# A content-adaptive 3x3 highpass: the blend's strips from 8 rows of all channels to 16 rows of half the channels

## What was changed

A strip becomes 16 rows, and a unit of work one half of the channels of a strip, so that a unit holds as many bytes as a strip did. A block becomes 6 columns: 16 rows by 8 input columns are again 128 pixels, and the band has 18 rows x 6 columns. Four blocks make a group, 11 groups a unit, and both halves of a strip use the same bands, of which 13 are kept; the spreads run ahead of the multiplications by up to 10 steps. Coefficients have two buffers of 18 rows instead of four of 10. A unit's store is one transfer of 16 rows, issued behind the second row addition, where a strip had two transfers of 4 rows, the first ahead of that addition. GpSimd refines an image in six pieces instead of four, and takes four of their steps in each unit instead of three in each strip. The blend is written out in full on every engine, without the loop over 12 strips. Of the changed functions the diff shows the new text; their old text stands above.

```diff
--- before.py
+++ after.py
-ZC = 14
+ZC = 6
 IC = ZC + 2
 BLOCKS_W = -(-W // ZC)
-GROUP = 3
+GROUP = 4
 GROUPS = -(-BLOCKS_W // GROUP)
 GROUP_COLS = GROUP * ZC
-LAST_COLS = W - (GROUPS - 1) * GROUP_COLS
-SR = TILE_ROWS
+SR = 2 * TILE_ROWS
 OR = SR + 2
 STRIPS = H // SR
+HALVES = STRIPS * CH
+STRIP_STEPS = CH * GROUPS
+STEPS = STRIPS * STRIP_STEPS
 KW_PITCH = W
+KW_TAIL = 8
 PARTS = 3
 KW_PLANES = PARTS * KK
 KW_SPLIT = ((0, 16), (16, KW_PLANES))
 PAD = 16
-XW = PAD + CH * SR * W + PAD
+XW = PAD + CH * TILE_ROWS * W + PAD
 QUARTERS = 4
 Q = P // QUARTERS
 QROWS = SR // QUARTERS
+GS = P // Q
 OUT_BANKS = 4
 OUT_BUFS = 3
 RING = 4
-KW_BUFS = 4
-KW_AHEAD = KW_BUFS - 1
-LOOP_STRIPS = SLOTS * OUT_BUFS
-STORES_OF = [len(range(b, STRIPS, OUT_BUFS)) for b in range(OUT_BUFS)]
-IMAGE_GROUPS = STRIPS * GROUPS
-HALF_GROUPS = 3
-CARRIES = 2 * (STRIPS - 1)
-STORE_PARTS = 2
-CHUNK_COLS = [9 * ZC, W - 9 * ZC]
+BANDS = 13
+SPREAD_LEAD = 10
+KW_BUFS = 2
+HALF_GROUPS = 6
+STORE_PARTS = 1
+CARRIES = 2 * (HALVES - CH)
+CHUNK_COLS = [14 * ZC, 14 * ZC, W - 28 * ZC]
...
-    kw = [sb(f"kw_strip{b}", [P, OR, KW_PITCH], bf16) for b in range(KW_BUFS)]
-    shared = sb("shared", [P, RING * GROUP * C])
-    turned = [shared[:, r * GROUP * C:(r + 1) * GROUP * C].rearrange("p (b c) -> p b c", c=C) for r in range(RING)]
-    band = [sb(f"band{t}", [P, GROUP, OR, ZC]) for t in range(RING)]
-    out_rows = [sb(f"out_rows{b}", [P, CH, OR, W]) for b in range(OUT_BUFS)]
+    kw = [sb(f"kw_strip{b}", [P, OR * KW_PITCH + KW_TAIL], bf16) for b in range(KW_BUFS)]
+    shared = sb("shared", [P, max(RING * GROUP * P, 4 * W + WH * UNIT_ROWS * JK)])
+    turned = [shared[:, r * GROUP * P:(r + 1) * GROUP * P].rearrange("p (b c) -> p b c", c=P) for r in range(RING)]
+    band = [sb(f"band{t}", [P, GROUP, OR, ZC]) for t in range(BANDS)]
+    out_rows = [sb(f"out_rows{b}", [P, OR, W]) for b in range(OUT_BUFS)]
...
+    def spread_at(x, follows, leads):
+        if x < SPREAD_LEAD and not follows:
+            return (0, x + 2) if x + 2 < GROUPS else None
+        n, k = divmod(x + STRIP_STEPS - SPREAD_LEAD, STRIP_STEPS)
+        return (n, k // 2) if k % 2 == 0 and (n < STRIPS or leads) else None
+    def carries(u, part):
+        img, u = divmod(u, HALVES)
+        return img * CARRIES + 2 * (u - CH) + part + 1
...
+    def store_rows(queue, img, u):
+        n, c = divmod(u, CH)
+        lo = 1 if n == 0 else 0
+        hi = SR + 1 if n == STRIPS - 1 else SR
+        buf = (img * HALVES + u) % OUT_BUFS
+        dst = bass.AP(out.tensor, (img * C + c * P) * (H * W) + (n * SR - 1 + lo) * W,
+                      [[H * W, P], [1, (hi - lo) * W]])
+        queue.dma_start(dst, out_rows[buf][:, lo:hi, :].rearrange("p y w -> p (y w)")).then_inc(stored[buf], 16)
+    def load_quarters(queue, img, u, quarters):
+        n, c = divmod(u, CH)
         src = x[bass.ds(img, 1)].rearrange("n (g k) h w -> k g (n h w)", k=Q)
         for q in quarters:
+            at = (n * SR + q * QROWS) * W
+            queue.dma_start(strips_in[u % SLOTS][q * Q:(q + 1) * Q], src[:, c * GS:(c + 1) * GS, at:at + QROWS * W])\
+                .then_inc(strip_in[u % SLOTS], 16)
...
+        def load_kw(img, n):
+            if n == 0:
                 sp.wait_ge(coefs_stored, 16 * coef_stores(CHUNKS * (img + 1)))
                 sp.wait_ge(cleared, 1)
+            src = coefs[bass.ds(img, 1)].rearrange("n p h w -> p (n h w)")
+            lo = 1 if n == 0 else 0
+            hi = OR - 1 if n == STRIPS - 1 else OR
+            at = n * SR - 1
+            for a, b in KW_SPLIT:
+                nc.sync.dma_start(kw[n % KW_BUFS][a:b, lo * W:hi * W], src[a:b, (at + lo) * W:(at + hi) * W])\
+                    .then_inc(kw_in[n % KW_BUFS], 16)
...
+        def blend(img, before, after):
+            for u in range(HALVES):
+                n, c = divmod(u, CH)
+                if c == 0 and (n + KW_BUFS < STRIPS or after[0] == "blend"):
+                    sp.wait_ge(spreaded, band_of(img, n + 1))
+                    load_kw(*((img, n + KW_BUFS) if n + KW_BUFS < STRIPS else (after[1], n + KW_BUFS - STRIPS)))
+                if u + SLOTS < HALVES or after[0] == "blend":
+                    sp.wait_ge(collected, step_of(img, u + 1))
+                    load_quarters(nc.sync, *((img, u + SLOTS) if u + SLOTS < HALVES else (after[1], u + SLOTS - HALVES)),
+                                  range(QUARTERS // 2))
                 elif after[0] == "scan":
+                    sp.wait_ge(turned_up, step_of(img, u + 1))
+                    enter_scan(after[1], u % SLOTS)
...
+        def spread(img, n, t):
+            s = band_of(img, n, t)
+            strip = s // GROUPS
             if t == 0:
+                pe.wait_ge(kw_in[strip % KW_BUFS], (strip // KW_BUFS + 1) * 16 * len(KW_SPLIT))
+            if s > 1:
+                pe.wait_ge(banded, s - 1)
+            src = bass.AP(kw[strip % KW_BUFS], t * GROUP_COLS,
+                          [[OR * KW_PITCH + KW_TAIL, P], [ZC, blocks_of(t)], [KW_PITCH, OR], [1, ZC]])
+            nc.tensor.matmul(spread_ps[s % 2][:, 0:blocks_of(t) * OR * ZC].rearrange("p (b y z) -> p b y z", y=OR, z=ZC),
+                             spread_sb[:, n % STRIPS * SR % K, :], src,
+                             start=True, stop=True, skip_group_check=True).then_inc(spreaded, 1)
+        def multiply(img, u, t):
+            g = step_of(img, u, t)
+            s = band_of(img, u // CH, t)
             pe.wait_ge(turned_up, g + 1)
+            pe.wait_ge(banded, s + 1)
+            if g >= OUT_BANKS:
+                pe.wait_ge(collected, g - OUT_BANKS + 1)
+            o = blend_ps[g % OUT_BANKS][:, 0:OR * GROUP_COLS].rearrange("p (y z) -> p y z", y=OR)
+            for b in range(blocks_of(t)):
+                last = nc.tensor.matmul(
+                    o[:, :, b * ZC:(b + 1) * ZC], turned[g % RING][:, b, :],
+                    band[s % BANDS][:, b, :, :], start=True, stop=True, skip_group_check=True)
+            last.then_inc(blended, 1)
+        def blend(img, before, after):
+            if before[0] == "scan":
+                shift(before[1], UNITS - 1)
             else:
                 pe.wait_ge(lifted, images * BLOCKS)
             pe.wait_ge(spread_ready, 1)
+            follows, leads = before[0] == "blend", after[0] == "blend"
+            if not follows:
+                for t in range(2):
+                    spread(img, 0, t)
+            for x in range(STEPS):
+                wanted = spread_at(x, follows, leads)
+                if wanted is not None:
+                    spread(img, *wanted)
+                multiply(img, *divmod(x, GROUPS))
+                if before[0] == "scan" and x == GROUPS:
+                    flip(before[1], UNITS - 1)
...
+        def collect(img, u, t):
+            g = step_of(img, u, t)
+            unit = img * HALVES + u
+            buf = unit % OUT_BUFS
+            if unit >= OUT_BUFS:
+                if t == 0:
+                    act.wait_ge(stored[buf], STORE_PARTS * 16 * (unit // OUT_BUFS))
+                if t in (0, HALF_GROUPS) and (unit - OUT_BUFS) % HALVES < HALVES - CH:
+                    act.wait_ge(carried, carries(unit - OUT_BUFS + CH, int(t > 0)))
+            act.wait_ge(blended, g + 1)
             cols = cols_of(t)
+            nc.scalar.copy(
+                out_rows[buf][:, :, t * GROUP_COLS:t * GROUP_COLS + cols],
+                blend_ps[g % OUT_BANKS][:, 0:OR * GROUP_COLS].rearrange("p (y z) -> p y z", y=OR)[:, :, 0:cols])\
+                .then_inc(collected, 1)
+        def blend(img, before, after):
+            for u in range(HALVES):
                 for t in range(GROUPS):
+                    collect(img, u, t)
+                    if before[0] == "scan" and (u, t) == (0, 3):
+                        exponent(before[1], UNITS - 1)
+                    if before[0] == "scan" and (u, t) == (1, 3):
+                        map_out(before[1], UNITS - 1)
+                if u + SLOTS < HALVES or after[0] == "blend":
+                    act.wait_ge(turned_up, step_of(img, u + 1))
+                    load_quarters(act, *((img, u + SLOTS) if u + SLOTS < HALVES else (after[1], u + SLOTS - HALVES)),
+                                  range(QUARTERS // 2, QUARTERS))
...
+        def mask_band(img, n, t):
+            s = band_of(img, n, t)
             blocks = blocks_of(t)
+            dve.wait_ge(spreaded, s + 1)
+            if s >= BANDS:
+                dve.wait_ge(blended, last_step_of(s - BANDS) + 1)
+            nc.vector.tensor_tensor(
+                band[s % BANDS][:, 0:blocks].rearrange("p b y z -> p b (y z)"),
+                spread_ps[s % 2][:, 0:blocks * OR * ZC].rearrange("p (b o) -> p b o", b=blocks),
+                mask.unsqueeze(1).to_broadcast((P, blocks, OR * ZC)), ALU.mult).then_inc(banded, 1)
+        def turn(img, u, t):
+            g = step_of(img, u, t)
+            unit = img * HALVES + u
             if t == 0:
```

(162 more changed lines are left out.)

116 lines of the change are left out of this document (10 added, 106 removed).

## The program it belongs to

```python
# x: (4, 256, 256, 256) float32, NCHW; w_comp (64, 256); w_gen (9, 64, 3, 3); b_gen (9,)
compressed = einsum('bchw,oc->bohw', x, w_comp)
logits = conv3x3(compressed, w_gen, padding='SAME') + b_gen
kw = softmax(logits, axis=1).reshape(B, H, W, 3, 3) * hamming2d
kw = kw / (kw.sum(axis=(-1, -2), keepdims=True) + 1e-08)      # 9 coefficients per pixel
xp = pad(x, 1, mode='reflect')                                 # over H and W
agg = sum(xp[:, :, i:i+H, j:j+W] * kw[:, i*3+j][:, None] for i in range(3) for j in range(3))
return x + (x - agg)
```

## Where the time went without the edit

| what | value |
|---|---|
| median of 3 runs | 2339.7 us (2334.26 to 2346.26) |
| profiled execution, its own time; its span | 2339.57 us; 2337.8 us |
| busy: PE, PE weight load, DVE, ACT, POOL | 93%, 74%, 63%, 42%, 61% |
| moved by DMA | 859.26 MB, mean 368 GB/s |
| share of 16 DMA engines: q1 (loads of SyncE), q0 (GpSimd), q10 (loads of ScalarE) | 48.5%, 32.1%, 18.0% |
| L515 PE blend matmuls, 128x140, x9728 | 1327.7 us busy, 288 ns each from start to end |
| L425 PE scan matmuls, weights 128x128, 108 columns, x2048 | 285.8 us busy, 283 ns each |
| L500 PE spread matmuls, x896 | 299.4 us busy |
| L618 ACT copies to `out_rows`, x1792 | 790.6 us busy |
| L308 POOL issues of stores, x256; L944 POOL row additions, x248 | 191.3 us; 318.5 us busy |

### One profiled run, no edit

How to read it: one execution, slowest core, us unless ns; L and a number is a source line. 1 busy time by engine, 2 the same in 40 slices (tenths; PEclk the granted TensorE clock), 3 DMA queues, 4 the chain that set the end, 5 groups by cost and what they waited for, 6 DMA issues and landing times. The chain is left out here.

```text
span 2337.8 us, 47211 instructions
## 1 busy us (share of the span) xinstructions
PE 2172.8 (93%) x15040; PEld 1740.4 (74%) x15040; DVE 1479.3 (63%) x2651; ACT 986.2 (42%) x2145; POOL 1414.4 (61%) x1368
## 2 busy tenths in 40 slices
PE   8999999999899899999989889888889998998998
PEld 3555555555598899945569889788788897998997
DVE  1333434444687788723467777676767786887886
ACT  1222222222255555612235445445445564565565
POOL 1000499969879873439608994871989994343333
PEclk9999999999899999999999989999999999999999
DMA  9999999999899999999989999999999999999998
GB/s 388 353 343 352 363 362 364 375 344 367 271 362 377 394 358 412 415 423 376 354 269 361 373 399 321 316 371 354 353 358 409 383 397 382 376 412 403 375 412 324
DMA packets 273419, 859.26 MB, mean 368 GB/s; under 512 B 25520, under 2 KB 35360, under 8 KB 240448
## 3 DMA queue, kind: packets, MB, share of 16 engines
q1 hardware_dynamic: 114112, 420.88, 48.5%
q0 software_dynamic: 78720, 292.09, 32.1%
q10 hardware_dynamic: 80384, 143.68, 18.0%
HBM read 564.49 MB, written 292.03 MB: 366 GB/s over the span
## 5 line engine op out<-in xcount | busy, mean ns | idle before, releaser
L515 PE MATMUL bank<-band,shared 128*128 128x140 f32 x9728 | 1327.7, 288 | 101.5 <-ACT out_rows L618 94.3
L515 PEld LDWEIGHTS bank<-band,shared 128*128 128x128 f32 x9728 | 1300.4, 195 | 137.5 <-ACT out_rows L618 78.8
L618 ACT COPY out_rows<-bank 128x420 f32<-128x420 f32 (+1 forms) x1792 | 790.6, 468 | 710.8 <-PE bank L515 442.7
L767 DVE STREAM_TRANSPOSE shared<-x_rows 128x768 f32<-128x768 f32 (+1 forms) x896 | 794.6, 887 | 0.2 <-issue 0.2
L754 DVE TENSOR_TENSOR band<-bank,const_sb 128x420 f32<-128x420 f32 x768 | 439.2, 572 | 318.7 <-PE bank L500 293.6
L411 PE MATMUL bank<-x_rows,comp_sb 128*64 128x512 f32 x2048 | 497.9, 607 | 13.3 <-DMA x_rows<-x 12.9
L308 POOL DMA_DIRECT2D out<-out_rows x256 | 191.3, 747 | 368.5 <-ACT out_rows L618 314.3
L944 POOL TENSOR_TENSOR out_rows<-out_rows 128x504 f32<-128x504 f32 x248 | 318.5, 1284 | 148.8 <-ACT out_rows L618 141.8
L573 ACT COPY shared<-bank 128x512 f32<-128x512 f32 x256 | 149.7, 585 | 595.2 <-PE bank L411 580.1
L875 POOL TENSOR_TENSOR norm<-norm,const_sb 128x16 f32<-128x16 f32 (+3 forms) x128 | 372.9, 2913 | 7.0
L425 PEld LDWEIGHTS bank<-gen_sb,shared 128*128 128x128 f32 x2048 | 250.2, 191 | 163.3 <-issue 144.4
(11 more groups left out here) (47 smaller groups left out, 790.9 us busy)
## 6 DMA issues: line engine op xcount, KB each, us to landing
x_rows<-x SPq DMA_DIRECT2D x256, 1024.0 KB, 7.9
out<-out_rows POOLq DMA_DIRECT2D x248, 1024.0 KB, 13.7
x_rows<-x SPq DMA_DIRECT2D x256, 512.0 KB, 13.5
x_rows<-x ACTq DMA_DIRECT2D x256, 512.0 KB, 11.2
kw_strip<-coefs SPq DMA_DIRECT2D x120, 80.0 KB
planes<-map_rows ACTq DMA_DIRECT2D x96, 96.0 KB, 6.6
kw_strip<-coefs SPq DMA_DIRECT2D x120, 55.0 KB
out<-out_rows POOLq DMA_DIRECT2D x4, 1280.0 KB, 13.9
```

The costliest lines, as they stand in the source:

```text
L515: last = nc.tensor.matmul(o[:, :, b * ZC:b * ZC + cols], turned[r][:, b, c * P:(c + 1) * P], band[r][:, b, :, 0:cols], start=True, stop=Tr ...
L618: nc.scalar.copy(out_rows[buf][:, c, :, t * GROUP_COLS:t * GROUP_COLS + cols], blend_ps[(2 * (j * GROUPS + t) + c) % OUT_BANKS][:, 0:OR * ...
L767: nc.vector.transpose(turned[(j * GROUPS + t) % RING][:, 0:n].rearrange("p b c -> p (b c)"), bass.AP(x_rows[j % SLOTS], PAD + t * GROUP_CO ...
```

## Timing with the edit

The edit cost 6.1% of the run time.

The changed kernel takes 2482.18 us (median of 4 runs, 2468.33 to 2491.65) against 2337.95 us: ratio 1.0607, 95% interval 1.0546 to 1.0668, so 144 us slower. The prediction was 2,310 us, faster, in a range of 2,255 to 2,360.

A forecast was written before the change was run, and what follows sets the result against it. The prediction took PE, DMA and DVE as close limits in the blends; savings of 6 to 8 us a blend, 25 to 35 us together, gave 2,310 us, range 2,255 to 2,360, with chance 0.63 of faster.

The forecast's parts named there:

- PE, DMA and DVE lie close together in the blends: Blends: PE 329 us an image, DMA some 346 us, DVE busy 84% of the stretch looked at.
- the four blends hold some 1,410 us: Whole kernel before: the four blends were taken to hold some 1,410 of the 2,340 us, 354 each.
- longer runs of loads and stores take 2% off DMA: DMA in the blends: with fewer halo rows of coefficients, longer runs save about 2%, 6 us.
- the engines' 412 GB/s: DMA in the blends: rate at full share, giving 346 us for some 143 MB an image.
- a matmul of 108 columns takes 107 ns: PE in the blends: estimate between 92 ns by columns and 140 ns in the scan; the weight load bounds it.
- PE needs 6 us an image less: PE in the blends: 320 to 325 us an image after the change, some 6 us less.
- the strongest way to slower: PE in the blends: matmuls at 140 ns need some 410 us an image, kernel about 2,560 us; slower overall 0.20.
- DVE rises by a tenth and stays below: DVE in the blends: transposes of 512 elements at 0.70 us plus masks raise its share to about 92%, below the others.
- the single store leaves 1 to 2 us later and eats a little: Stores in the blends: the single store leaves 1 to 2 us later, eating some of the gain from 13 bands.
- GpSimd's coefficient stores grow by half: GpSimd: its coefficient stores grow by half while its carries halve; no time was given for either.

## Afterwards

### Why the prediction was wrong

The forecast was a gain of some 28 us; the kernel lost 144. The main cause, 105 of the 144 us, is the size of the store's packets. A unit (16 rows of half the channels) stores its 16 rows in one transfer, 16 KB in one contiguous run of DRAM for each channel, and the trace shows it as packets of 16,384 bytes; the loads of x beside it, on two queues, have 4,096. The three queues take turns by packets, as the shares show: 16/(16+4+4) is 0.67, and the store held 0.6 to 0.8 of the engines while it ran. The kernel before had 4/(4+2+2), 0.5, and its store held 0.45 to 0.6 in 252 of 310 us. The Trainium skill, "DMA: Bandwidth & Descriptors", section "Queues, rings and completion order", says that each engine goes round the queues "at *packet* granularity"; the trace agrees with turns of whole packets, with these shares, if what the profile records as a packet is taken for one of the page's (which it draws as several descriptors, and no run here shows whether that is the same).

So the store rushes through in 7 to 9 us of a unit of 12.6 us on the mean, and for the rest the loads are alone, and alone these loads are slow: 15 bytes/ns an engine, 240 GB/s, where beside a store they have 24 to 26 bytes/ns and all together move 412 to 420 GB/s. The traces read as a ceiling on the loads together rather than as a speed of each packet: with the changed kernel's store cut to one row of 16 they moved 227 GB/s in the slices of 1 us in which they held 0.7 to 0.8 of the engines (stores held 0.2), and 246 GB/s where they held all. A store beside them then takes time of the engines that the loads couldn't use. Stretches without a store grew from 10% to 24% of the blends.

With the store cut into two transfers with packets of 8 KB and nothing else changed the kernel took 2,376.9 us instead of 2,482.2, and the stretches were back at 10%. With the store of the kernel before made one of 8 KB packets, against its loads of 2 KB, that kernel went from 2,337.3 to 2,393.0 us. In both runs the number of transfers changed with the size of the packets, and no run parts the two; the shares of the engines, which follow the packets' bytes in all four kernels, speak for the size.

The second cause is GpSimd's refining of the coefficients ahead of the first blend. Six pieces an image instead of four cost more instructions and half again as many stores of coefficients; nine pieces lie ahead of blend 0 instead of six, GpSimd came out of them 35 us later, and also began on the next piece before the first store. ScalarE filled its three output buffers and waited 30 us, and PE with it, 27 us. Two pieces of image 1 ahead of the blend instead of three took the kernel with the 8 KB packets from 2,376.9 to 2,344.1 us. That leaves 8 us (0.36%, interval 0.22 to 0.49%) over the kernel before; no run splits them further.

The price of the tiling on PE is in the traces too. The clock granted to PE (TensorE) is at full (2.4 GHz) or at half (1.2 GHz) in these traces; of its busy time at half, half is lost against full, and busy time less that loss is its work at full clock. For the blends 1 to 3, estimated in this way from busy times and clock records, in us:

```
                              span    PE idle   busy at half clock,   PE's work at
                                                half of it lost       full clock
before                        1127      105       66, 33                989
after                         1205      122      110, 55               1028
after, packets of 8 KB        1127       70       59, 30               1027
after, one row of 16 stored   1034        5        9, 4                1024
```

Of the 78 us that these blends took longer, some 39 are more work, 17 more waiting and 22 the clock, which fell around waits: PE was busy 2.61 of the 5 us from 2235 us on in the kernel after, and had 0.66 of the clock in the next 5. With the packets cut the added work is still there, and less waiting pays for it; that is why these blends took as long as before, and not because the new tiling costs PE nothing.

Point by point:

- That PE, DMA and DVE lie close together in the blends: right for full speed, and the reason why the error on DMA came through. That the four blends hold some 1,410 us was a wrong reading: they took 362 and 1,126, 1,488 in all, 372 each and not 354.
- That longer runs of loads and stores take 2% off DMA: this is the step that failed, in its sign. The sum treated the engines' 412 GB/s as a rate that belongs to the kernel, and divided bytes by it. It belongs to a mix: a store beside the loads at all times. The stores' own rate rose by 3% (25.5 to 26.3 bytes/ns), as said; the loads' fell by 17% (23.3 to 19.4), since the larger packet of the one changed when the other had company. The bytes fell by 0.25% (859.26 to 857.15 MB). In the blends 1 to 3 DMA moved 345 GB/s on the mean, where the kernel before moved 370: 7% lost in place of 2% gained. The trace of the kernel before had already shown this: in the 11 us of its last blend that had no store it moved 194 GB/s, its engines three quarters busy and its loads at 16 bytes/ns an engine.
- That a matmul of 108 columns takes 107 ns, bound by the weight load, and PE needs 6 us an image less: right that a matmul does not fall with its columns to 92 ns, wrong in sign for the engine. That the weight load is what holds it up fits, but no run isolates it. The sum was off by itself: 2,752 matmuls of 107 ns and 176 spreads of 0.19 us are 328 us, not 320 to 325. A pair of steps took 1.98 us, of which 16 matmuls 1.77, so 110.6 ns each against 119 before, with 13% more of them. An image needs 172 x 1.77 + 176 x 0.21 = 341 us of PE, 12 more than before and not 6 less. The table above has 13 (39 us in three blends). With the stores cut to single rows the blends 1 to 3 took 345 us each, against 351 for the kernel before with a quarter of its stores left; there PE still stood idle 51 us, against 5, so the two do not show the tiling to be free.
- That these matmuls might keep the 140 ns of the scan's, the strongest way to slower: no. The side was right, the reason wrong; the forecast named no slower case in DMA at all.
- That DVE rises by a tenth and stays below: right. A transpose of 512 elements took 687 ns, for 700 foreseen, and DVE was busy 943 us in the blends 1 to 3 against 864. PE waited 16 us for turned blocks there, but DVE itself had waited 59 us for loads of x.
- That the single store leaves 1 to 2 us later and eats a little: nothing speaks against it. Issued ahead of the addition again, the lower half of a store in two transfers gave 4 us (2,373.1 against 2,376.9), within the noise.
- That GpSimd's coefficient stores grow by half: seen, and given no price, because GpSimd looked idle enough on average. At one point it was not: it stood ahead of blend 0 with everybody waiting behind its first store. That was 33 us.

The wait that the profile names last, PE for coefficients (93 us in the blends 1 to 3), invites the story of two coefficient buffers instead of four. The runs refuse it: with two buffers and the store's packets cut to 8 KB it is 13 us, and in the kernel before, with four buffers and its store made one of 8 KB packets, 84 us. The coefficients came late when the loads were slow, whatever the number of buffers.

Left open: why the blend's loads have a ceiling of some 240 GB/s, 15 bytes/ns an engine, while the scan's loads, alone too and of 8 KB packets over 128 partitions, have 24 bytes/ns. The blend's go to 32 partitions each; packets of 2 KB had 16 bytes/ns there and of 4 KB 15, so the step from 2 to 4 KB is not it. In the run with one row of 16 stored, the loads of one queue alone moved 228 (SyncE) and 257 GB/s (ScalarE), and both together 258. The Trainium skill, "DMA: Bandwidth & Descriptors", section "Latency and other measured facts", has copies between DRAM tensors with a row pitch of 4 and 8 MiB at half the rate of 512 KiB, and no pitch below that. Here the pitch is 256 KB in both stages, so the pitch alone doesn't explain the difference, and no run here varied it or the number of partitions. Nor was the kernel before run with a late store in small packets, so in its loss of 56 us the size and the moment are parted only by the runs on the changed kernel.

### What to carry to other kernels

Where DMA engines are busy all the time, a transfer's packet size (the bytes of one contiguous run) is also its weight against the other queues: when making one side's runs longer, keep the ratio of store to load packets such that both last through the whole period, and look at GB/s in slices shorter than the period, for the busy share hides it and the mean doesn't say where it is. A bandwidth read from a trace is the bandwidth of its mix of reads and writes. Two kernels that take the same time need not do the same work: ask of each how much its busiest engine waited, and at what clock. And an engine that is half idle on average still needs a check of where its first result is due after a long job of its own.

### What the runs showed of the hardware that was not expected

- Loads of x into 32 partitions at a time reached 240 GB/s alone (15 bytes/ns an engine, busy share 0.99) and 24 to 26 bytes/ns an engine with a store in flight: the mix moved 412 to 420 GB/s. With the store cut to one row of 16, their total was 227 GB/s at 0.7 to 0.8 of the engines and 246 GB/s at all of them.
- The shares of the engines followed the ratio of packet bytes: a store of 16,384-byte packets against two queues of 4,096 held over 0.6 in 188 of 360 us, one of 8,192 in 70 of 340, the largest part of that run's time being at 0.45 to 0.6 (157 us).
- A float32 matmul instruction with a 128x128 weight load took 119 ns for 140 columns and 110.6 ns for 108, at full granted clock: 23% fewer columns gave 7%.
